# Layer 3 feed-forward: the output stored group by group within the combine stage

## What was changed

`last_stores` is gone. In the Layer 3 call of `combine`, SyncE, which had no instructions in this stage, waits for each turn's last addition and then stores that turn's four batches (512 KB), and at the end waits for all eight stores.

```diff
-def last_stores(nc, sh):
-    stored = nc.alloc_semaphore("out_stored")
-    with nc.Block() as block:
-        @block.sync
-        def _(sp):
-            for q in range(4):
-                b = BATCH // 4
-                sp.dma_start(sh.dram["out"][q * b:(q + 1) * b].rearrange("b s d -> s b d"),
-                             sh.x[:, q * b:(q + 1) * b, :]).then_inc(stored, 16)
-            sp.wait_ge(stored, 64)
...
         used, step = core.sem("gathered_used"), core.sem("combine_step")
+        stored = core.sem("out_stored")
         block = ctx.enter_context(nc.Block())
+
+        if not relu:
+            @block.sync
+            def _(sp):
+                for t in range(TURNS):
+                    rows = slice(t * G, (t + 1) * G)
+                    sp.wait_ge(step, (t + 1) * 3)
+                    sp.dma_start(sh.dram["out"][rows].rearrange("b s d -> s b d"), sh.x[:, rows, :]).then_inc(stored, 16)
+                sp.wait_ge(stored, TURNS * 16)
...
                 experts_phase(nc, sh, phase, following)
-        last_stores(nc, sh)
```

## What the kernel has to compute

```python
def _moe(x, Wg, bg, w1, w2):
    t = x.reshape(-1, D)
    probs = jax.nn.softmax(t @ Wg.T + bg, axis=-1)
    topw, topi = jax.lax.top_k(probs, K)                 # K = 2 of E = 8
    topw = topw / jnp.sum(topw, axis=-1, keepdims=True)
    combine = jnp.sum(jax.nn.one_hot(topi, E) * topw[..., None], axis=1)
    ...                                                  # acc += combine[:, e] * expert_e(t)
x = x + _L3_ffn_ref(_layernorm(x, axis=-1), L3_ffn_Wg, L3_ffn_bg, L3_ffn_w1, L3_ffn_w2)
return x
```

## The kernel as it stood

| what | before |
|---|---|
| time, median of 3 runs | 3724.42 us (3723.75 to 3725.43) |
| the profiled execution's own time | 3727.05 us |
| its span | 3725.3 us |
| TensorE / VectorE / ScalarE / GpSimd busy | 80% / 62% / 45% / 32% |
| DMA, mean over the span | 82 GB/s |

### Profiler output for the unedited kernel

How to read it: one execution, slowest core, us unless ns; L and a number is a source line. 1 busy time by engine, 2 the same in 40 slices (tenths; PEclk the granted TensorE clock), 3 DMA queues, 4 the chain that set the end, 5 groups by cost and what they waited for, 6 DMA issues and landing times. The chain is left out here.

```text
span 3725.3 us, 76296 instructions
## 1 busy us (share of the span) xinstructions
PE 2976.9 (80%) x23925; PEld 2111.7 (57%) x23926; DVE 2305.7 (62%) x5054; ACT 1691.5 (45%) x2884; POOL 1206.2 (32%) x1311
## 2 busy tenths in 40 slices
PE   5996899999979987999807999995554999724980
PEld 4885232222238876899805777773333777624980
DVE  5887566656335556044386665657997788752653
ACT  3774788888834432333203444442443566400110
POOL 1111455555514432610051222220000777433005
PEclk9998899999989998999958999997776999866995
DMA  2001444444340006622222111100001433312224
GB/s 98 15 15 33 117 130 115 125 119 130 97 157 16 14 23 218 245 70 70 70 82 87 37 41 35 42 28 15 1 0 69 138 116 116 129 62 85 92 89 128
DMA packets 197391, 304.33 MB, mean 82 GB/s; under 512 B 23808, under 2 KB 134528, under 8 KB 191104
## 3 DMA queue, kind: packets, MB, share of 16 engines
q1 hardware_dynamic: 184816, 268.49, 22.9%
q0 software_dynamic: 12432, 34.10, 2.8%
HBM read 215.46 MB, written 78.64 MB: 79 GB/s over the span
## 5 line engine op out<-in xcount | busy, mean ns | idle before, releaser
L2249 ACT ACTIVATE params<-L0f_Z,params 128x1024 f32<-128x1024 f32 x512 | 532.9, 1113 | 95.6 <-PE L0f_Z L2306 95.4
L2225 POOL TENSOR_TENSOR L0f_mixed<-L0f_mixed,L0f_gated 128x512 f32<-128x512 f32 x240 | 322.7, 1344 | 307.7 <-DVE L0f_gated L2471 306.2
L2306 PE MATMUL L0f_Z<-params,L0f_w_stacked 128*128 128x512 f16 x1024 | 299.1, 391 | 41.6 <-ACT params L2249 23.3
L2471 DVE SCALAR_TENSOR_TENSOR L0f_gated<-L0f_O,params 128x512 f32<-128x512 f32 x240 | 180.1, 750 | 223.9 <-PE L0f_O L2315 198.7
L841 POOL TENSOR_TENSOR L2x_probs<-L2x_probs,L2x_recip_den 128x512 f32<-128x512 f32 x128 | 133.2, 1041 | 457.3 <-DVE L2x_recip_den L1046 457.3
L2315 PE MATMUL L0f_O<-params 128*32 128x512 f32 x2048 | 276.8, 613 | 0.5 <-ACT params L2249 0.5
L2306 PEld LDWEIGHTS L0f_Z<-params,L0f_w_stacked 128*128 128x128 f16 x1024 | 71.0, 99 | 298.5 <-ACT params L2249 258.4
L1935 ACT ACTIVATE L1ftiles_hidden<-L1ftiles_H,L1ftiles_b_tile 128x128 f32<-128x128 f32 x292 | 83.4, 369 | 196.1 <-PE L1ftiles_H L1958 196.1
L1036 DVE TENSOR_REDUCE L2x_row_max<-L2x_S 128x4 f32<-128x512 f32 x128 | 88.1, 689 | 131.5 <-PE L2x_S L953 131.5
L859 ACT ACTIVATE L2x_qT<-L2x_gen 128x512 f32<-128x512 f32 x64 | 38.2, 597 | 258.1 <-PE L2x_gen L934 258.1
L2054 POOL DMA_INDIRECT L1fcombine_gathered<-rows_out_dram,L1f_slots x64 | 61.9, 967 | 280.1 <-PEq L2036 256.4
(11 more groups left out here) (508 smaller groups left out, 7570.5 us busy)
## 6 DMA issues: line engine op xcount, KB each, us to landing
params<-gates_dram SPq DMA_DIRECT2D x512, 128.0 KB, 3.1
params<-side_dram SPq DMA_DIRECT2D x32, 1024.0 KB, 4.9
keysT_dram<-L1fplace_keysT SPq DMA_DIRECT2D x32, 512.0 KB, 3.0
L2x_kT<-keysT_dram SPq DMA_DIRECT2D x32, 512.0 KB, 3.9
rows_in_dram<-L1froute_zero SPq DMA_DIRECT2D x2, 4864.0 KB, 23.5
L1ftiles_rows<-rows_in_dram SPq DMA_DIRECT2D x76, 128.0 KB, 2.0
rows_in_dram<-L3froute_zero SPq DMA_DIRECT2D x2, 4864.0 KB, 22.9
L3ftiles_rows<-rows_in_dram SPq DMA_DIRECT2D x76, 128.0 KB, 2.0
```

The costliest lines, as they stand in the source:

```text
L2225: pool.tensor_tensor(acc[:, b.slot, m % KT, :], acc[:, b.slot, m % KT, :], tmp[:, m % 2, :], ALU.add).then_inc(mixed, 1)
L2249: act.activation(hid[:, n % 4, :, :], Z[:, n % 2, :, :], ACT.Gelu, bias=w["b1"][:, n // 4:n // 4 + 1]).then_inc(hid_ready, 1)
L2306: mm = pe.matmul(Z[:, n % 2, s, :], w1s[:, e, :], stack[:, b.slot, t, 2 * half + s, :], start=True, stop=True)
L2471: dve.scalar_tensor_tensor(out=out, in0=O[:, m % 2, :], scalar=w["b2"][:, e:e + 1], in1=gb[:, e % AHEAD, m % KT, :], op0=ALU.add, op1=ALU. ...
```

## Forecast, written ahead of the run

GpSimd's gathers, one every 1.25 us, set the pace, with the stores exposed behind them. An exposed 3.0 + 1.3 + 0.5 + 0.2 = 5.0 us replaces 15.5, saving 10.5 less about 0.7: 3724.4 - 9.8 = 3714.6 us, range 3711.8 to 3718.8.

## On the chip

Change in run time: -0.26%.

| what | before | after |
|---|---|---|
| time, median of 9 runs each, same chip | 3723.75 us (3721.57 to 3726.64) | 3714.11 us (3711.1 to 3716.76) |
| ratio after / before, 95% interval | | 0.9974 [0.9964, 0.9984] |
| span of the profiled execution | 3725.3 us | 3714.8 us |
| first gather of the combine stage to the end of the last addition | 85.93 us | 85.78 us |
| last addition to the span's end | 15.5 us | 4.1 us |

The kernel became 9.6 us faster, 0.26%; the interval reaches from 0.16% to 0.36%, so the gain is clear; that it exceeds 0.2% is likely but not certain.

A forecast was written before the change was run, and what follows sets the result against it.

The forecast's parts named there:

- GpSimd's issue sets the pace of the combine stage, and stores beside it cost little: Combine stage: one gather every 1.25 us (0.95 busy, 0.30 issue), about 10 us a turn; seven stores issued while GpSimd gathers.
- 0.7 us against the gain: Combine stage: estimated loss of about 0.7 us for gathers running beside stores, most such delay vanishing in the two buffers.
- strongest opposite case: Combine stage: gathers' issue stands still while a store is in flight, 21 us longer, 3735 us; slower had chance 0.03.
- Exposed behind the last addition is one 512 KB store, priced at 3.0 us: Kernel's end: one 512 KB SBUF-to-DRAM store stays exposed, 3.0 us from issue to landing.
- The stage's end is not saved but moves behind the store: 1.3 us, and 0.5 us of tail behind it: Kernel's end: combine stage's end and barriers, 1.33 us, only move behind the store, followed by 0.5 us of tail.
- 0.2 us for the hand-over to SyncE, an allowance: Between the last addition and the last store: 0.2 us allowed for the hand-over to SyncE.
- 5.0 had been summed: After the last addition: store 3.0, stage's end 1.3, tail 0.5 and hand-over 0.2, 5.0 us in place of 15.5.
- it counted from 3724.4 us: Whole kernel: the time before the change, 3724.4 us, from which the prediction subtracted 9.8 us.

## Afterwards

### Why the prediction came out: the overlap paid, and the stage's end was too dear

The main cause: seven of the eight stores now run beside the gathers, so that 4.1 us in place of 15.5 us stand between the last addition and the end. With the same stores in the same stage, but all held until the last addition, the kernel took 3723.73 us, where the kernel before, run along with it, took 3723.97; with the overlap kept and the last store put back into a stage of its own it took 3713.61 us. The overlap is the gain; the removed stage is worth about 0.5 us of it.

- *GpSimd's issue sets the pace of the combine stage, and stores beside it cost little.* Right. First gather to last addition took 85.78 us with the stores beside it and 85.93 without. The prediction set 0.7 us against the gain for this. These two traces show no loss, but they do not settle a term so small: with all stores held back the stretch was 85.6 us, and with the last store in its own stage, or four stores of 1 MB, it was 86.4 and 86.2. That is 85.8 to 86.4 us with stores beside the gathers and 85.6 to 85.9 without, so the cost lies between nothing and 0.8 us. Its strongest opposite case, gathers that stand still while a store is in flight, 21 us longer, is ruled out: with three times the stores the stage was 3.4 us longer, and the issue of the gathers was not slowed.
- *Exposed behind the last addition is one 512 KB store, priced at 3.0 us by a store of that size elsewhere in the kernel.* Right: it took 0.37 us to issue and 2.5 us to land, 2.9 in all, and storing 1 MB last in place of 512 KB lengthened the tail from 4.1 to 5.6 us.
- *The stage's end is not saved but moves behind the store: 1.3 us, and 0.5 us of tail behind it.* This step failed in size: 1.2 us in place of 1.8. The prediction kept the whole of what stood before and behind the stores: the end of the combine stage and the start of the next (1.33 us), and that next stage's own end (0.5 us). With the last stage gone there is one end left and no start between. With the last store put back into its own stage, 1.35 us stood before it and 0.4 behind, and the tail was 4.66 us against 4.11, so the extra stage costs 0.55 us. How that splits into its start and its end no run shows.
- *0.2 us for the hand-over to SyncE, an allowance.* Too dear: measured 0.04 us.

So the tail was 4.1 us where 5.0 had been summed, and in this trace the allowance of 0.7 us was not needed. By the two traces alone the end of the kernel became 15.5 - 4.1 = 11.4 us shorter; 0.15 us came from the gathers, and 1.0 us went to a combine stage that began later, which the change does not touch. The spans differ by 10.5 us, and the medians by 9.6 us. Why the medians gain less than the end of the kernel did, no run shows. The prediction's 3714.6 us lies 0.5 us from the median of 3714.11, closer than its terms were: the tail was 0.9 us too dear and the allowance up to 0.7 us, it counted from 3724.4 us where the median of nine runs is 3723.75, and whole runs of the changed kernel spread over 5.7 us (3711.1 to 3716.76). The mechanism was right; that the time agrees within 0.5 us is partly luck.

Of the stores that stood exposed at the end, both issued from SyncE, the one of 512 KB took 2.9 us from issue to landing and the one of 1 MB 4.4 us. The second 512 KB thus cost 1.5 us, some 350 GB/s, which leaves a fixed part of some 1.4 us (estimates from these two rows). The Trainium skill, page "DMA: Bandwidth & Descriptors", section "Anatomy of one DMA — SWDGE (gpsimd) path", gives a fixed part of about 2.0 us and a part of bytes at 436 GB/s for DMAs issued from GpSimd; an estimate by it is 3.2 us for 512 KB and 4.4 us for 1 MB. The smaller store was 0.3 us below it, and the larger one meets it only because, by the estimates above, a smaller fixed part and slower bytes cancel there.

### What to carry to other kernels

Where a last stage only moves finished data out, look at how the stage ahead of it is paced. Here an engine's issue set its pace and the DMA engines had room (a busy share of 0.35 in that stage before), so stores issued as data became ready cost at most 0.8 us there, and what stayed exposed was the landing of the last one and the stage's end. Price the rest by the last store's size, and keep heavy transfers away from the last turn's loads, which have no later work to hide behind: with three times the stores they landed 3.1 us later. Merging the two stages was a gain of its own only by the removed stage's start and end, here about 0.5 us.

### What the runs showed of the hardware

The pace of the indirect gathers did not follow the stores even when three times the store traffic ran beside them: in the windows from 3625 to 3705 us the mean went from 103 GB/s (before) to 148 (the change) to 226 (three times), and from the start of the first gather to that of the 64th it took 79.6, 79.5 and 79.8 us. With all stores held back it took 79.2 us, and with the last store in its own stage 80.1, so these differences do not follow the traffic. The windows (us, PE, PEld, DVE, ACT and POOL busy, granted clock, DMA share, GB/s) of before, of the change and of three times the stores:

```profile
3625.00:3705.00 80.00, 0.00 (x0) 0.00 (x0) 24.75 (x63) 0.00 (x0) 60.41 (x63) 0.50 0.35 103
```

```profile
3625.00:3705.00 80.00, 0.00 (x0) 0.00 (x0) 24.76 (x63) 0.00 (x0) 60.80 (x64) 0.50 0.50 148
```

```profile
3625.00:3705.00 80.00, 0.00 (x0) 0.00 (x0) 24.67 (x63) 0.00 (x0) 60.54 (x63) 0.50 0.70 226
```

GpSimd is busy for 60 to 61 of the 80 us in all three while the DMA share doubles. Contention showed in the landing times and not in the issue of the gathers: they landed in 2.7 us in the median and 3.9 at the longest before, 2.8 and 4.0 with the change, 3.1 and 6.1 with three times the stores. Also, eight stores of 512 KB issued back to back drained in the same time as four of 1 MB, 13.8 against 13.7 us, so cutting the output into smaller stores cost next to nothing by itself.
